# The MLP of a half block beside the other half's chain, one fc1 and one fc2 per slot

## The diff under test

The chain of a half and the MLP of a half no longer take turns. In slots 0 to 7 of iteration n TensorE runs the MLP of the second half of block n - 2 beside the chain of the first half of block n - 1; in slots 8 to 15 it runs the MLP of the first half of block n - 1 beside the chain of its second half. Each slot has one fc1 and one fc2 (the fc2 of the column group before). Bank 0 of `turn` belongs to fc1, so an fc1 now waits for the GELU of the one before it; bank 1 belongs to the chain, which works on 128 rows at a time. `h2h` and `h2l` have a copy for each half, and x is loaded into a tile of its own, `xnext`. VectorE prepares masks two slots ahead throughout and splits the attention sums' arithmetic over two slots; `attend` of slot 0 stands behind that slot's fc1 and fc2 and waits for the four accumulators one by one. The first row iteration has half an MLP, and behind the last `attend` three halves of MLP remain instead of two. Layer norm, attention sums and waits of the loads are regrouped to match; a smaller scratch for DMA descriptors is asked for.

```diff
         work = sb("work", [P, 2080], F32)
-        h2h = sb("h2h", [P, KC, 256], F32R)
-        h2l = sb("h2l", [P, KC, 256], F32R)
+        xnext = sb("xnext", [P, 2, D], F32)
+        h2h = sb("h2h", [P, 2, KC, 256], F32R)
+        h2l = sb("h2l", [P, 2, KC, 256], F32R)
...
             def load_x(m, p):
-                sp.dma_start(xrows[:, 2 * p:2 * p + 2, :],
+                sp.dma_start(xnext[:, :, :],
                              x[bass.ds(m * 512 + p * 256, 256), :].rearrange("(t p) d -> p t d", p=P))\
-                  .then_inc(x_landed[p], 16)
+                  .then_inc(x_landed, 16)
...
+            def move_h2(m, p, t, of=turn[:, 1, :]):
+                act.wait_ge(h2_turned, 4 * m + (2 * p + t + 1))
+                act.activation(h2h[:, p, :, P * t:P * t + P], of.rearrange("p (c i) -> p c i", c=KC), ACT.Copy)\
+                   .then_inc(h2h_ready, 1)
+            def gelu(m, p, h, of=turn[:, 0, :]):
 
                 act.wait_ge(fc1_done, 16 * m + (8 * p + h + 1))
...
+                act.activation(m_f[:, h % 2, :], of[:, 0:256], ACT.Gelu, bias=c1[:, h:h + 1])
+                act.activation(m_h[:, h % 2, :], of[:, 0:256], ACT.Gelu, bias=c1[:, h:h + 1])\
                    .then_inc(gelu_done, 1)
...
+            def gelu_of_slot(n, j, halves):
+                if j < 8 and halves > 1:
+                    gelu(n - 2, 1, j)
+                if j >= 8 and halves > 0:
+                    gelu(n - 1, 0, j - 8)
+            def chain(m, j):
+                if j == 4:
+                    move_hT(m)
+                if j in (7, 8):
+                    move_h2(m, 0, j - 7)
+                if j in (14, 15):
+                    move_h2(m, 1, j - 14)
+            def slot(n, j, halves=2, last=False):
+                if j >= 1:
+                    gelu_of_slot(n, j - 1, halves)
+                if halves:
+                    chain(n - 1, j)
+                if not (last and j >= 13):
                     take_signs(n + (j + 3) // 16, (j + 3) % 16)
...
+                if not (last and j >= 11):
                     load_next(n + (j + 5) // 16, (j + 5) % 16, last)
...
+                if not (last and j >= 10):
                     to_bytes(n + (j + 6) // 16, (j + 6) % 16)
...
+                if j == 15:
+                    gelu_of_slot(n, 15, halves)
...
-                if b == 0 and not (isinstance(n, int) and n == 0):
-                    pe.wait_ge(evac_step, EV * n + (4 - EV))
-                pe.wait_ge(mask_step, 48 * n + (3 * b + 3))
+                pe.wait_ge(mask_step, 32 * n + (2 * b + 2))
                 pe.sem_inc(masks_taken, 1)
                 if isinstance(n, int) and n == 0:
                     pe.wait_ge(uv_rest, 6 * (b // 4) + 6)
                 for s in range(SUB):
+                    if b == 0 and not (isinstance(n, int) and n == 0):
+                        pe.wait_ge(evac_step, EV * n + (s + 1 - EV))
+                        pe.sem_inc(masks_taken, 1)
...
+            def turn_h2(m, p, t, to=turn[:, 1, :]):
+                pe.wait_ge(xhat2_ready, 4 * m + (2 * p + t + 1))
+                if t == 0:
+                    pe.wait_ge(x1_done, 4 * m + (2 * p + 2))
+                else:
+                    pe.wait_ge(h2l_ready, 4 * m + (2 * p + 1))
                 for c in range(KC):
...
+                    mm = pe.transpose(to[:, P * c:P * c + P], xhat[:, t, P * c:P * c + P], ident[:])
+                mm.then_inc(h2_turned, 1)
+            def fc1(m, p, h, to=turn[:, 0, :], free=0):
+                if h == 0:
+                    pe.wait_ge(h2l_ready, 4 * m + (2 * p + 2))
+                if not (isinstance(m, int) and m == 0 and p == 0 and h == 0):
+                    pe.wait_ge(gelu_done, 16 * m + (8 * p + h - free))
                 for c in range(KC):
                     w, wl = w1h[:, c, P * h:P * h + P], w1l[:, c, P * h:P * h + P]
...
+                    pe.matmul(to[:, 0:256], w, h2h[:, p, c, :], start=(c == 0), stop=False)
+                    pe.matmul(to[:, 0:256], w, h2l[:, p, c, :], start=False, stop=False)
+                    mm = pe.matmul(to[:, 0:256], wl, h2h[:, p, c, :], start=False, stop=(c == KC - 1))
...
                 pe.wait_ge(m_ready, 16 * m + (8 * p + h + 1))
+                if h == 0 and not (isinstance(m, int) and m == 0 and p == 0):
+                    pe.wait_ge(out_added, 2 * m + p)
...
+            def chain(m, j):
+                if j == 3:
+                    turn_h(m)
+                if j in (4, 5):
+                    fc(m, 0, j - 4)
+                if j in (6, 7):
+                    turn_h2(m, 0, j - 6)
+                if j in (11, 12):
+                    fc(m, 1, j - 11)
+                if j in (13, 14):
+                    turn_h2(m, 1, j - 13)
+            def slot(n, j, halves=2):
+                if j:
+                    attend(n, j)
+                if halves:
+                    chain(n - 1, j)
+                if j < 8 and halves > 1:
+                    fc1(n - 2, 1, j)
+                if j >= 8:
+                    fc1(n - 1, 0, j - 8)
+                if j == 0 and halves > 1:
+                    fc2(n - 2, 0, 7)
+                if 1 <= j < 9 and halves > 1:
+                    fc2(n - 2, 1, j - 1)
+                if j >= 9:
+                    fc2(n - 1, 0, j - 9)
                 if j == 0:
...
+                    attend(n, j)
...
             pe.wait_ge(c1_ready, 1)
+            pe.wait_ge(w_low, 16)
             for j in range(16):
-                attend(1, j)
-                if j == 4:
-                    pe.wait_ge(w_low, 16)
-                rows(0, j, first=True)
+                slot(1, j, halves=1)
             with pe.Fori(2, NB) as n:
                 for j in range(16):
-                    attend(n, j)
-                    rows(n - 1, j)
+                    slot(n, j)
...
+            for j in range(8):
+                if j == 3:
+                    turn_h(m, to=acc[:, 3, :])
+                if j in (4, 5):
+                    fc(m, 0, j - 4, to=acc[:, j % 2, :])
+                if j in (6, 7):
+                    turn_h2(m, 0, j - 6, to=acc[:, 2 + j % 2, :])
+                fc1(m - 1, 1, j, to=turn[:, j % 2, :], free=1 if j else 0)
+                if j == 0:
+                    fc2(m - 1, 0, 7)
+                else:
+                    fc2(m - 1, 1, j - 1)
+            for j in range(8):
+                if j in (3, 4):
+                    fc(m, 1, j - 3, to=acc[:, j % 2, :])
+                if j in (5, 6):
+                    turn_h2(m, 1, j - 5, to=acc[:, 2 + j % 2, :])
+                fc1(m, 0, j, to=turn[:, j % 2, :], free=1)
+                if j == 0:
+                    fc2(m - 1, 1, 7)
+                else:
+                    fc2(m, 0, j - 1)
+            for j in range(8):
+                fc1(m, 1, j, to=turn[:, j % 2, :], free=1)
+                if j == 0:
+                    fc2(m, 0, 7)
+                else:
+                    fc2(m, 1, j - 1)
             fc2(m, 1, 7)
...
+            def slot(n, j, halves=2, last=False):
+                m = n - 1
+                def turns(*ahead):
                     for i in ahead:
...
+                        if not (last and j + i >= 16):
                             turn_piece(n + (j + i) // 16, (j + i) % 16)
 
...
+                def low_m_of(j):
+                    if j < 8 and halves > 1:
+                        low_m(n - 2, 1, j)
+                    if j >= 8 and halves > 0:
+                        low_m(n - 1, 0, j - 8)
+                if j == 0 and halves > 1:
+                    low_m(n - 2, 0, 7)
+                if j == 1 and halves > 1:
+                    add_out(n - 2, 0)
+                if j == 9 and halves > 1:
+                    add_out(n - 2, 1)
+                if not (last and j >= 13):
+                    own_signs(n + (j + 3) // 16, (j + 3) % 16)
+                if halves:
+                    if j in (7, 8):
+                        low_h2(m, 0, j - 7)
+                    if j in (14, 15):
+                        low_h2(m, 1, j - 14)
+                if j:
+                    low_m_of(j - 1)
+                if halves:
+                    if j in (5, 6):
+                        add_attention(m, 0, j - 5)
+                    if j in (12, 13):
+                        add_attention(m, 1, j - 12)
+                if j % 4 == 0:
+                    turns(4, 5)
+                if j % 4 in (1, 2):
+                    turns(5)
+                if not (last and j >= 14):
+                    masks(n + (j + 2) // 16, (j + 2) % 16)
+                if halves:
+                    if j < 2:
+                        attention_rows(m, j)
+                    if j in (5, 6):
+                        normalise2(m, 0, j - 5)
+                    if j in (12, 13):
+                        normalise2(m, 1, j - 12)
+                if j == 15:
                     sum_parts(n)
```

(185 more changed lines are left out.)

173 lines of the change are left out of this document (30 added, 143 removed).

## The program it belongs to

```python
h = _layernorm(x, ln1_g, ln1_b)
Wh = h @ W
f_src = Wh @ a[:F_OUT, 0]
f_dst = Wh @ a[F_OUT:, 0]
e = f_src[:, None] + f_dst[None, :]
e = jnp.where(e >= 0, e, ALPHA * e)
att = jax.nn.softmax(jnp.where(adj > 0, e, MASK_VAL), axis=1)
h_prime = att @ Wh
attn_out = h_prime @ fc_w.T + fc_b
x = x + attn_out
h2 = _layernorm(x, ln2_g, ln2_b)
m = jax.nn.gelu(h2 @ fc1_w.T + fc1_b, approximate=False)
m = m @ fc2_w.T + fc2_b
return x + m
```

## Baseline

| | |
|---|---|
| median of three runs | 1908.84 us (1903.74 to 1913.18) |
| the profiled execution, its span | 1914.61 us, 1912.9 us |
| TensorE matmuls busy | 1699.8 us, 89% of the span |
| VectorE busy | 1298.9 us, 68% |
| ScalarE busy | 1205.9 us, 63% |
| GpSimd busy | 253.1 us, 13% |
| `attend` matmuls, L719 and L721 | 4096 each, 790.1 and 789.3 us |
| idle before L719, most of it ended by VectorE's masks | 159.7 us, of which 123.3 |
| DMA | 331.26 MB, mean 173 GB/s |

### Profiler output for the unedited kernel

The page is one execution under the profiler, slowest core; times in us unless marked ns, Lnnn a source line. Parts: engine busy times, 40 slices in busy tenths (PEclk is TensorE's granted clock), DMA queues, the critical chain, the costliest instruction groups (busy, mean ns, idle before and its releaser), DMA issues.

```text
span 1912.9 us, 39848 instructions
## 1 busy us (share of the span) xinstructions
PE 1699.8 (89%) x14105; PEld 1578.2 (83%) x14105; DVE 1298.9 (68%) x2317; ACT 1205.9 (63%) x1524; POOL 253.1 (13%) x226
## 2 busy tenths in 40 slices
PE   5873759999998989899999989999999999999989
PEld 5863658888888888898888888888988888888877
DVE  5767876767677676667676676776666767766732
ACT  2656576666766666666767676666667676766512
POOL 2211330111110111101111101111001111011110
PEclk9996879999999999999999999999999999999989
DMA  6747996787776768576777767685767777776400
GB/s 153 174 95 173 253 232 152 176 204 189 200 191 174 194 162 202 144 199 163 204 188 191 190 178 187 173 204 149 197 160 204 188 193 188 189 191 159 120 23 23
DMA packets 176798, 331.26 MB, mean 173 GB/s; under 512 B 22400, under 2 KB 22592, under 8 KB 174528
## 3 DMA queue, kind: packets, MB, share of 16 engines
q1 hardware_dynamic: 101312, 185.65, 38.9%
q10 hardware_dynamic: 75264, 142.64, 29.8%
HBM read 311.41 MB, written 16.81 MB: 172 GB/s over the span
## 4 chain that ended last, share of the span: by engine, by line
issue 71%; PE 10%; POOL 7%; DMA 5%; DVE 2%; ACT 2%; ACTq 1%; SPq 0%; POOLq 0%; DVEq 0%
POOL xrows L458 4%; DMA adj_ring<-in_adj 4%; PE rowp L667 2%; POOL xrows L448 2%; PE turn L681 1%; POOL rstd L455 1%; PE acc L719 1%; PE acc L721 1%; PE turn L755 1%; PE turn L757 1%; PE turn L756 1%; PE rowp L764 1%; PE rowp L765 1%; PE rowp L766 1%; DMA lnc<-in_ln_b 1%
## 5 line engine op out<-in xcount | busy, mean ns | idle before, releaser
L719 PE MATMUL acc<-uv,edges 128*128 128x195 bf16 x4096 | 790.1, 260 | 159.7 <-DVE edges L990 123.3
L721 PE MATMUL acc<-uv,signs 128*128 128x195 bf16 x4096 | 789.3, 261 | 0.0
L719 PEld LDWEIGHTS acc<-uv,edges 128*128 128x128 fp8e4 x4096 | 425.0, 104 | 192.2 <-issue 182.0
L550 ACT ACTIVATE byte_ring<-adj_ring 128x2048 int8<-128x2048 int32 x256 | 487.2, 1904 | 119.4 <-DMA adj_ring<-in_adj 63.3
L561 ACT ACTIVATE signs<-srows,d_tab 128x512 int8 (+1 forms) x541 | 426.1, 861 | 41.3 <-issue 37.3
L721 PEld LDWEIGHTS acc<-uv,signs 128*128 128x128 fp8e4 x4096 | 422.1, 103 | 4.9
L612 ACT ACTIVATE m_f<-turn,c 128x256 f32<-128x256 f32 x256 | 121.2, 473 | 398.0 <-PE turn L757 397.8
L1063 DVE TENSOR_TENSOR m_l<-m_f,m_h 128x256 fp32r<-128x256 f32 x256 | 112.4, 441 | 316.9 <-ACT m_h L613 315.6
L755 PE MATMUL turn<-h2h,w1h 128*128 128x256 f32 x1024 | 294.5, 288 | 1.4 <-DVE h2l L1057 1.4
L757 PE MATMUL turn<-h2h,w1l 128*128 128x256 f32 x1024 | 290.8, 284 | 0.0
L756 PE MATMUL turn<-h2l,w1h 128*128 128x256 f32 x1024 | 290.7, 284 | 0.0
(11 more groups left out here) (122 smaller groups left out, 1534.1 us busy)
## 6 DMA issues: line engine op xcount, KB each, us to landing
adj_ring<-in_adj ACTq DMA_DIRECT2D x512, 256.0 KB, 4.9
adj_ring<-in_adj SPq DMA_DIRECT2D x512, 256.0 KB, 5.0
xrows<-in_x SPq DMA_DIRECT2D x32, 512.0 KB, 9.0
out_rows<-xrows SPq DMA_DIRECT2D x32, 512.0 KB, 6.7
adj_ring<-in_x SPq DMA_DIRECT2D x16, 256.0 KB, 5.1
adj_ring<-in_x ACTq DMA_DIRECT2D x16, 256.0 KB, 5.3
srows<-f_src_rows SPq DMA_DIRECT2D x16, 256.0 KB, 6.7
xrows<-in_fc_wT SPq DMA_DIRECT2D x16, 256.0 KB, 8.8
```

The costliest lines, as they stand in the source:

```text
L550: act.activation(byte_ring[:, at, :].bitcast(I8), adj_ring[:, slot, :], ACT.Sign, scale=-1.0, bias=0.5)\
L719: pe.matmul(acc[:, s, 0:PART], eb[:, (b // 4) % 2, b % 4, P * s:P * s + P, k], uv[:, c, 0:PART], start=(c == 0), stop=(c == NT - 1), skip_ ...
L721: mm = pe.matmul(acc[:, s, PART:2 * PART], sbm[:, b % CR, P * s:P * s + P, k], uv[:, c, PART:2 * PART], start=False, stop=(c == NT - 1), s ...
```

## On the chip

Faster: a run takes 7.4% less time than it did.

The kernel after takes 1767.89 us (median of four, 1765.6 to 1771.72) against 1909.99 us of the kernel before: a ratio of 0.926, with a 95% interval of 0.923 to 0.929. That is 142 us less.

A forecast was written before the change was run, and what follows sets the result against it. TensorE was taken to bound the kernel at 106.5 us an iteration; 8 us less each, 120 us over 15, against a loss of 5 to 10 us at the ends, gave 1800 us, range 1765 to 1865 us.

The forecast's parts named there:

- TensorE bounds the kernel, and its idle time in the slots of the chain is what can be won: Per iteration: TensorE busy 92.90 of 100 us; its 7.1 us idle lie in slots holding only attention and chain.
- The piece of 2.22 us at the start of an iteration: TensorE's idle time put down to attention sums; four fc1 and fc2 would now stand ahead of the waiting attention.
- The idle time falls from 7 us an iteration to 3 us: Most of TensorE's 7 us idle goes; VectorE's crowded slots (sums, output add, layer norm) keep about 3 us.
- The lost clock: TensorE's clock falls after idle pieces, averaging 0.95; about 5 us an iteration is lost, most of it expected back.
- 98.5 us an iteration, 8 us less: Expected iteration length after the change, from 106.5 us before; 120 us less over 15 iterations.
- The ends lose 5 to 10 us: Half an MLP, some 23 us, moves from iteration two behind the last attention, only partly given back; 6.4 us filled.
- The way to the other side: Single-bank fc1 waits for each GELU, a microsecond per slot: 111 us an iteration, about 1975 us; chance of slower 0.08.

## Looking back

### Why the prediction was right

The forecast was 1800 us, with a range of 1765 to 1865 us; measured were 1767.9 us against 1910.0 us, near the lower end.

The main cause of the gain: TensorE no longer stands waiting for VectorE's masks in slots without MLP, and with those waits goes the lower clock that followed them. These waits were 68.3 us in iterations 2 to 15 and are none after the change. TensorE's whole idle time there was 96.3 us before and 15.8 us after, and its matmuls, the same ones, took 1372.6 us before and 1316.2 us after; together that is 136.9 of the 142.9 us between the two profiled spans.

- *TensorE bounds the kernel, and its idle time in the slots of the chain is what can be won.* Right for the masks: 68.3 of the 96.3 us were two late masks in each iteration, and they are gone.
- *The piece of 2.22 us at the start of an iteration is a wait for the attention sums, and four fc1 and fc2 ahead of the attention hide it.* Wrong. The sums had been taken 4.9 us before that wait ended. TensorE was waiting for its own loop: the branch at the end of a pass takes its sequencer 4.7 us (median), of which queued matmuls cover a part. These 13 waits made 28 us of the idle time before and make all of the 15.8 us after. The branch has become shorter (3.9 us), why is not shown. That the forecast counted this piece among what goes cost it little.
- *The idle time falls from 7 us an iteration to 3 us, since VectorE's crowded slots keep some.* Right in kind, but this is the term that was mis-sized: it fell from 6.9 us (96.3 over 14) to 1.1 us, and those are the starts of the passes, with no wait for another engine. The crowded slots cost nothing; on average VectorE is busy for 4.7 of the 5.9 us that a slot lasts (1047.7 and 1332.0 us over 224 slots). Even where two of its sign operations took 3.06 us in place of 0.92 us beside GpSimd, TensorE never waited.
- *The lost clock comes back.* Right: the granted clock went from 0.96 to 1.00 in that stretch, and the matmuls took 56.4 us less over 14 iterations, 4.0 us each, where about 5 us had been estimated. That all of it is the clock is not shown: with GpSimd's addition left out of the kernel before, the clock was 1.00 as well, and the same matmuls still took 1338.3 us, 22.1 us more than after the change.
- *98.5 us an iteration, 8 us less.* It became 95.1 us, 9.8 us less. The 106.5 us that the forecast started from were one iteration; the 14 take 104.9 us on average.
- *The ends lose 5 to 10 us.* Wrong: they gain 6.0 us. The second iteration, which has lost half of its MLP, gave back 20.8 of the estimated 23 us (104.2 to 83.5 us; the DMA share is 0.97 there, so there may have been little more to have). The end took only 16.7 us more (77.1 to 93.8 us); its chain now runs beside the MLP of another half. The stretch up to the first sums gave 2.0 us.
- *The way to the other side: fc1 has one bank and waits for each GELU.* It didn't happen here, where fc2 and in most slots the next attention lie between two fc1: there is no such wait in these iterations. It does happen with two fc1 and fc2 in half of the slots, where the late MLP, the bank and the buffers were kept and the lists of the other engines fitted to it: 53.6 us of waits for the GELU, and 2028 us in all (ratio 1.058). The late MLP, the bank and the buffers gained nothing in that arrangement; with one fc1 and one fc2 per slot the kernel gains 142 us. Which part of the change gains how much is not shown beyond that.

What the forecast hadn't seen is why the masks were late. A GpSimd addition of 2.4 us stretched one mask operation in each half block from 0.69 us to 2.25 us or more, in the very slots where TensorE had little else to do; ten masks that another addition of that size stretched in slots with MLP cost TensorE no wait. With that addition left out but for one column, the kernel before takes 1833.0 us, 77 us less, and the kernel after 1761.5 us, 6 us less. So about half of the gain (77 - 6 = 71 us) is that the new order makes TensorE almost insensitive to this delay. The other 71.5 us, between those two runs, are there without it: in iterations 2 to 15 the first of them still had 57.1 us of idle time (18.4 us of it late masks, some 28 us starts of a pass), the second 14.0 us, all at starts of a pass. That the order at the start of an iteration was not the cause is shown by moving the attention of slot 0 behind two fc2 alone: 1905.9 us, ratio 0.998, and the waits at the start of a pass stay, 24.0 us of them under another name.

### What to carry to other kernels

Where a bounding engine alternates between slots full of work and slots with little, compare the time of the other engines' work in a light slot with that engine's own, not the averages: a share of 67% hid waits of 2 to 3 us here. Spreading the heavy work evenly gives every engine the same time in each slot and can absorb delays, but it needs work that does not depend on the slot's own chain, which is what the half iteration's delay and the second buffers provide. Before rebuilding a schedule, look at the single operation in front of the wait: here a third engine more than tripled its time, and without that engine's addition the old schedule already had half of the gain (moving the addition elsewhere wasn't tried). And check what a wait is put down to against the value that it waits for: a name such as "sums" can stand for the loop's own branch.

### What the runs showed of the hardware

- GpSimd's addition of 1024 elements per partition slows some of VectorE's operations while it runs: a mask operation with two inputs in SBUF took 2.25 and 2.73 us in place of 0.69 us, and two sign operations with one tensor input 3.06 us in place of 0.92 us. GpSimd's own operation took 2.4 to 2.7 us.
- The clock does not fall in proportion to the idle time. The kernel before had 96.3 us of waits in iterations 2 to 15 at a granted clock of 0.96; with GpSimd's addition of the output bias left out it still had 57.1 us of them (1395.4 - 1338.28), at 1.00.
- Each new pass of the loop costs TensorE time: the branch takes its sequencer 4.7 us before and 3.9 us after (medians) and 0.08 us where it leaves the loop. Behind the matmuls that were queued TensorE then stood still for 2.2 us each time before (28 us in 13 times) and for 1.2 us after (15.8 us in 13 times), the only idle time that is left there.
